# The hidden activations of a routed feed-forward layer transposed by VectorE and a trip through DRAM instead of TensorE

**Profiler page.** The page is one execution under the profiler, slowest core; times in us unless marked ns, Lnnn a source line. Parts: engine busy times, 40 slices in busy tenths (PEclk is TensorE's granted clock), DMA queues, the critical chain, the costliest instruction groups (busy, mean ns, idle before and its releaser), DMA issues.

```text
span 428.8 us, 10531 instructions
## 1 busy us (share of the span) xinstructions
PE 398.6 (93%) x2483; PEld 335.3 (78%) x2484; DVE 213.2 (50%) x582; ACT 207.0 (48%) x452; POOL 251.3 (59%) x247
## 2 busy tenths in 40 slices
PE   6977779789899999999999999999999999999982
PEld 6644447467688888888888888888888888888872
DVE  2555898799353344444433543443344434434441
ACT  1559786546633364256327523573336435723220
POOL 3105678694596459539935963399326953992113
PEclk9998998899899999999999999999999999999998
DMA  8970016404346316414441551145411731122112
GB/s 272 401 304 25 26 53 225 152 21 128 136 134 212 50 26 203 141 25 108 155 130 25 191 152 25 25 122 166 106 25 25 221 123 26 24 33 33 14 15 32
DMA packets 19439, 46.19 MB, mean 108 GB/s; under 512 B 2304, under 2 KB 13696, under 8 KB 16320
## 3 DMA queue, kind: packets, MB, share of 16 engines
q1 hardware_dynamic: 11632, 35.18, 23.7%
q0 software_dynamic: 6528, 9.09, 12.0%
q10 hardware_dynamic: 1248, 1.57, 1.0%
HBM read 37.10 MB, written 9.00 MB: 108 GB/s over the span
## 4 chain that ended last, share of the span: by engine, by line
PE 72%; POOL 5%; DMA 4%; issue 2%; ACT 1%; DVE 1%; POOLq 0%; DVEq 0%
PE att L1084 21%; PE sc L1062 21%; PE qbank L1062 10%; PE misc L1062 10%; PE pT L1072 6%; DMA rows_scratch<-x 3%; POOL dn L491 2%; PE att L1008 2%; ACT gu L682 1%; DMA out<-xT_all,index_out 1%; POOL dn L422 1%; DMA xT_all<-rows_scratch,index_in 1%; POOL xT_all L509 1%; POOL route L469 0%; POOL out L567 0%
## 5 line engine op out<-in xcount | busy, mean ns | idle before, releaser
L567 POOL DMA_INDIRECT out<-xT_all,index_out x34 | 54.6, 1605 | 110.5 <-DVE xT_all L1378 101.3
L1084 PE MATMUL att<-dn,hT 128*128 x816 | 113.7, 289 | 1.5 <-DVE xT_all L1378 1.5
L1084 PEld LDWEIGHTS att<-dn,hT 128*128 128x128 f32 x816 | 101.5, 190 | 1.7 <-issue 1.7
L1062 PE MATMUL sc<-gu,xT 128*128 x408 | 102.1, 399 | 0.0
L1062 PEld LDWEIGHTS sc<-gu,xT 128*128 128x128 f32 x408 | 74.2, 188 | 14.7
L1062 PE MATMUL misc<-gu,xT 128*128 x204 | 81.2, 398 | 2.3 <-DVE xT L1348 1.1
L1062 PE MATMUL qbank<-gu,xT 128*128 x204 | 81.0, 397 | 0.0
L416 POOL TENSOR_TENSOR gu<-wraw,gu 128x2048 f32 (+1 forms) x14 | 64.5, 4623 | 1.6 <-issue 1.5
L1355 DVE TENSOR_TENSOR xT_all<-xT_all,sc 128x512 f32<-128x512 f32 x34 | 23.4, 688 | 84.1 <-ACT xT_all L766 84.1
L766 ACT ACTIVATE xT_all<-misc 128x512 f32<-128x512 f32 x34 | 20.3, 597 | 71.2 <-PE qbank L1062 71.2
L1355 DVE TENSOR_TENSOR xT_all<-xT_all,qbank 128x512 f32<-128x512 f32 x34 | 23.4, 687 | 58.8 <-ACT xT_all L766 58.8
(11 more groups left out here) (202 smaller groups left out, 470.4 us busy)
## 6 DMA issues: line engine op xcount, KB each, us to landing
wraw<-in_gu SPq DMA_DIRECT2D x16, 1024.0 KB, 5.6
wraw<-in_dn SPq DMA_DIRECT2D x8, 1024.0 KB, 5.1
x<-in_x SPq DMA_DIRECT2D x8, 266.0 KB, 12.4
xT_all<-in_xT SPq DMA_DIRECT2D x4, 512.0 KB, 12.1
out<-x SPq DMA_DIRECT2D x8, 256.0 KB, 2.9
rows_scratch<-x SPq DMA_DIRECT2D x3, 532.0 KB, 3.6
out<-xT_all,index_out POOLq DMA_INDIRECT x34, 3.9
rows_scratch<-x SPq DMA_DIRECT2D x2, 266.0 KB, 4.4
```

The source lines that it names most:

```text
L567: nc.gpsimd.indirect_dma_start(out=out_d, out_offset=bass.IndirectOffsetOnAxis(ap=index, axis=0), in_=y[:, r, :], in_offset=None, compute_ ...
L1062: mm = nc.tensor.matmul(bank[2 * hf + n][:, :], xT[:, par, xp, k, :], gu_part(where, wp, k * 2 * I + col, HALF), start=(k == 0 and xp == 0 ...
L1084: mm = nc.tensor.matmul(bank[6][:, 0:D], hT[:, hf, hp, j * P:(j + 1) * P], dn_part(where, wp, (hf * JH + j) * D, D), start=(hf == 0 and j ...
```

**Timings so far.**

- time, median of 3 runs: 433.31 us (431.94 to 433.75)
- profiled execution's own time: 430.82 us
- its span in the trace: 428.8 us
- mean granted TensorE clock: 0.981 of full speed
- TensorE busy (weight loads apart): 398.6 us, 93%
- VectorE busy: 213.2 us, 50%
- ScalarE busy: 207.0 us, 48%
- GpSimd busy: 251.3 us, 59%
- bytes moved by DMA: 46.19 MB, mean 108 GB/s

**Reference program.**

```python
x = x + tanh(g_xattn) * xattn(layernorm(x), ctx_1024, Wq, Wk, Wv, Wo)
# the feed-forward layer
t = layernorm(x).reshape(-1, 256)
probs = softmax(t @ gate_w.T)                  # 8 experts
w, idx = top_k(probs, 2); w = w / w.sum(-1)
for e in range(8):
    g, u = split(t @ gate_up_proj[e].T, 2)     # 1024 each
    acc += combine[:, e] * (silu(g) * u @ down_proj[e].T)
x = x + tanh(g_ffn) * acc
```

**Change tried.**

- The transposes of h by TensorE stay for blocks 0, 1 and from 31 on. For blocks 2 to 30, `turn_blocks` on VectorE turns each 32x32 square of h in place within its quarter of the partitions; SyncE (`send`) writes the block of 512 KB to a scratch in DRAM and reads it back in four DMAs with its quarters exchanged; `take_in` on ScalarE copies what arrived once into the PSUM banks, where `h_low` reads it, and once more as the high part.
- The second matrix of these blocks is applied two blocks behind the first, not one, and both halves of it follow each other.
- SyncE's plain loads of the weights from the seventh piece on are now indirect DMAs of GpSimd, issued behind the subtraction that frees the buffer (`load_behind`). The second matrix of the next expert is split one step later, and each product waits only for the pieces that it reads.
- VectorE waits, ahead of block 2, until all rows of x have been stored, since the buffers of the exchange lie over x. The scatter of the result comes three blocks behind.

```diff
-PAIRS = (FULL - LEAD) // 2
+PAIRS = (FULL - LEAD) // 2 - 2
 HALF = I // 2
 JH = HALF // P
 GU = KC * 2 * I
 DN = (I // P) * D
 RING = 4
 CODES = 8 * (E - 2) + 7
+FIRST_SENT, LAST_SENT = LEAD, FULL - 2
+QUARTERS = 4
+QW = I // QUARTERS
+ARRIVALS = 16 * QUARTERS
...
+    h_d = nc.dram_tensor("h_scratch", (2, P, I), F32, kind="Internal").ap()
...
+        spent = x[:, :, :].rearrange("p t n -> p (t n)")
+        turned = [spent[:, I * q:I * (1 + q)] for q in range(2)]
+        arrived = [spent[:, I * (2 + q):I * (3 + q)] for q in range(2)]
+        assert 4 * I <= NT * XW
...
-            for q in range(5, 3 * E):
-                load_piece(q)
+            load_piece(5)
+
+            def send(s, par, n):
+
+                mine = h_d[par]
+                sp.wait_ge(h_turned, s * 2 - (2 * FIRST_SENT - 2))
+                if n >= 1:
+                    sp.wait_ge(h_in[par], n * ARRIVALS)
+                sp.dma_start(mine[:, :], turned[par]).then_inc(h_out, 16)
+                sp.wait_ge(h_out, s * 16 - 16 * (FIRST_SENT - 1))
+                sp.wait_ge(hT_hi, s * 2 - 2)
+                for q in range(QUARTERS):
+                    sp.dma_start(arrived[par][q * QUAD:(q + 1) * QUAD, :].rearrange("r (a w) -> r a w", a=QUARTERS),
+                                 mine[:, q * QW:(q + 1) * QW].rearrange("(a r) w -> r a w", a=QUARTERS))\
+                      .then_inc(h_in[par], 16)
+
+            for s in range(FIRST_SENT, LAST_SENT + 1):
+                send(s, s % 2, (s - FIRST_SENT) // 2)
...
+            def load_behind(e, p):
+
+                pool.sem_inc(index_settled, 1)
+                nc.gpsimd.tensor_scalar(w_row[:, p:p + 1], w_row[:, p:p + 1], c("w_row_step")[:, p:p + 1],
+                                        c("w_row_last")[:, p:p + 1], ALU.add, ALU.min).then_inc(w_row_ready, 1)
+                pool.wait_ge(w_row_ready, 3 * e + (p + 1))
+                table = (gu_d.rearrange("e p (h n) -> (e p h) n", h=PIECES_GU) if p < 2
+                         else dn_d.rearrange("e p n -> (e p) n"))
+                pool.sem_inc(index_settled, 1)
+                nc.gpsimd.indirect_dma_start(out=wraw[:, p * PIECE:(p + 1) * PIECE], out_offset=None, in_=table,
+                                             in_offset=bass.IndirectOffsetOnAxis(ap=w_row[:, p:p + 1], axis=0))\
+                  .then_inc(w_behind[p], 16)
+
             def split_low(e, p):
 
                 pool.wait_ge(w_hi, 3 * e + (p + 1))
                 where = e & 1
                 nc.gpsimd.tensor_tensor(piece_of(where, 1, p), wraw[:, p * PIECE:(p + 1) * PIECE],
                                         piece_of(where, 0, p), ALU.subtract).then_inc(w_lo, 1)
+                pool.wait_ge(w_lo, 3 * e + (p + 1))
+                load_behind(e, p)
...
             def middle_piece(s):
 
                 v = pool.value_load(tab[0:1, 1, bass.ds(s, 1)], min_val=0, max_val=CODES)
+                with pool.If((v & 2) > 0):
+                    split_low((v >> 3) + 1, 1)
+
+            def end_pieces(s):
+                v = pool.value_load(tab[0:1, 1, bass.ds(s, 1)], min_val=0, max_val=CODES)
                 with pool.If(v > 0):
-                    split_low((v >> 3) + 1, 1)
-
-            def end_pieces(s):
+                    split_low((v >> 3) + 1, 2)
                 v = pool.value_load(tab[0:1, 2, bass.ds(s, 1)], min_val=0, max_val=CODES)
                 with pool.If(v > 0):
-                    for p in range(3):
-                        with pool.If((v & (1 << p)) > 0):
-                            split_low((v >> 3) + 1, p)
+                    split_low((v >> 3) + 1, 0)
+                    with pool.If((v & 2) > 0):
+                        split_low((v >> 3) + 1, 1)
+
+            def behind(s):
+                return () if s < 3 else (3,) if s < FULL else (3, 2) if s == FULL else (2, 1) if s == FULL + 1 else (1,)
 
             def step(s, r, lead=False):
                 if not lead:
                     middle_piece(s)
                 pool.wait_ge(index_kept, s * 2 + 3)
                 here, ahead = (r + 1) % RING, (r + 2) % RING
-                scatter(s - 1, r, index_out[:, r:r + 1])
+                for back in (behind(s) if isinstance(s, int) else (3,)):
+                    q = (r + 1 - back) % RING
+                    scatter(s - back, q, index_out[:, q:q + 1])
...
+                if isinstance(e, int):
+                    act.wait_ge(w_in[p], (e + 1) * 16)
+                else:
+                    act.wait_ge(w_behind[p], (e - 1) * 16)
...
+            def take_in(s, par, n):
+
+                act.wait_ge(h_in[par], (n + 1) * ARRIVALS)
+                by_chunk = arrived[par].rearrange("p (a j c) -> p j a c", a=QUARTERS, j=2 * JH)
+                whole = lambda ap: ap.rearrange("p (j a c) -> p j a c", j=JH, a=QUARTERS)
+                for jh in range(2):
+                    act.wait_ge(hT_split, s * 2 + (jh - 1))
+                    nc.scalar.activation(whole(bank[4 + jh][:, :]), by_chunk[:, jh * JH:(jh + 1) * JH, :, :], ACT.Copy)\
+                      .then_inc(hT_made, 1)
+                for jh in range(2):
+                    act.wait_ge(half_summed if jh == 0 else y_made, s)
+                    nc.scalar.activation(whole(hT[:, jh, 0, :]), by_chunk[:, jh * JH:(jh + 1) * JH, :, :], ACT.Copy)\
+                      .then_inc(hT_hi, 1)
+
             def middle_piece(s):
                 v = act.value_load(tab[0:1, 1, bass.ds(s, 1)], min_val=0, max_val=CODES)
+                with act.If((v & 2) > 0):
+                    split_high((v >> 3) + 1, 1)
+
+            def end_pieces(s):
+                v = act.value_load(tab[0:1, 1, bass.ds(s, 1)], min_val=0, max_val=CODES)
                 with act.If(v > 0):
-                    split_high((v >> 3) + 1, 1)
-
-            def end_pieces(s):
+                    act.wait_ge(y_made, s - 1)
+                    split_high((v >> 3) + 1, 2)
                 v = act.value_load(tab[0:1, 2, bass.ds(s, 1)], min_val=0, max_val=CODES)
                 with act.If(v > 0):
-                    if not isinstance(s, int) or s >= 1:
-                        act.wait_ge(y_made, s)
-                    for p in range(3):
-                        with act.If((v & (1 << p)) > 0):
-                            split_high((v >> 3) + 1, p)
+                    split_high((v >> 3) + 1, 0)
+                    with act.If((v & 2) > 0):
+                        split_high((v >> 3) + 1, 1)
+
+            def sent_step(s, par, n=None):
+                if n is not None:
+                    take_in(s - 2, par, n)
+                gate(s, 0)
+                if n is None and s == FIRST_SENT:
+                    h_high(s - 1, 1)
+                x_high(s + 1, 1 - par)
+                stage(s + 2, par)
+                middle_piece(s)
+                gate(s, 1)
+                end_pieces(s)
 
             def step(s, par):
+                if s == FULL:
+                    take_in(s - 2, par, PAIRS + 1)
                 gate(s, 0)
+                if s == FULL:
+                    h_high(s - 1, 0)
                 h_high(s - 1, 1)
                 x_high(s + 1, 1 - par)
-                if isinstance(s, int):
-                    with act.If(last >= s + 2):
-                        stage(s + 2, par)
-                    with act.If(last < s + 2):
-                        act.sem_inc(x_staged, 1)
-                        act.sem_inc(weights_kept, 1)
-                else:
+                with act.If(last >= s + 2):
                     stage(s + 2, par)
+                with act.If(last < s + 2):
+                    act.sem_inc(x_staged, 1)
+                    act.sem_inc(weights_kept, 1)
                 middle_piece(s)
                 gate(s, 1)
...
-                    pe.wait_ge(w_lo, PIECES_GU if isinstance(s, int) and s < LEAD else (e + 1) * 3)
+                    pe.wait_ge(w_lo, PIECES_GU if isinstance(s, int) and s < LEAD else e * 3 + PIECES_GU)
...
-                if isinstance(s, int) and s == 0 and hf == 0:
-                    pe.wait_ge(w_lo, 3)
+                if hf == 0:
+                    pe.wait_ge(w_lo, 3 if isinstance(s, int) and s < LEAD else e * 3 + 3)
...
-                if hf == 1:
-                    mm.then_inc(y_made, 1)
+                mm.then_inc(y_made if hf == 1 else half_summed, 1)
 
             def expert_of(s):
                 return pe.value_load(tab[0:1, 0, bass.ds(s, 1)], min_val=0, max_val=E - 1)
@@ -1094,18 +1191,47 @@
             def number_of_last():
                 return pe.value_load(last_block[0:1, 0:1], min_val=FULL - 1, max_val=NBLK - 1)
 
-            def step(s, par, read_last=False):
+            def sent_step(s, par, read_last=False):
                 e = expert_of(s)
                 expand(s, par, 0, e)
+                if isinstance(s, int) and s == FIRST_SENT:
+                    e_before = expert_of(s - 1)
+                    transpose_h(s - 1, 1)
+                    contract(s - 1, 0, e_before)
```

(163 more changed lines are left out.)

**Predicted.** TensorE was taken to bound the kernel. From 433.3 us, 21 us were taken off for the transposes of 29 blocks and 2 us added for stalls, VectorE's wait and doubled work: 414 us, range 408 to 431.

**Effect.** New time over old: 1.078, so slower.

The changed kernel took 467.24 us (median of 4 runs, 463.39 to 471.25) against 432.64 us of the kernel before on the same chip: a ratio of 1.078 (95% interval 1.075 to 1.082), 34.6 us slower. The forecast was 414 us.

A forecast was written before the change was run, and what follows sets the result against it.

The forecast's parts named there:

- removing the transposes of h: TensorE, blocks 2 to 30: four transposes per half gone, 0.72 us for each of 29 blocks, 21 us less.
- 18 or so more DMA issues: GpSimd: added issues, some 2 us each with their waits, claimed to lie beside TensorE's path.
- h makes its trip in 7 to 10 us: Exchange through DRAM: out and back in 7 to 10 us, ScalarE wanting h 10 to 12 us after the second turn.
- such stalls: ScalarE waiting for late h where weights travel too; with VectorE's wait and block 32's doubled work, 2 us added.
- the doubled work at block 32: Extra work at block 32, within the 2 us added for stalls and VectorE's wait ahead of block 2.
- The share of the DMA engines: DMA engines, 1.05 MB more per block: h needs 2.9 us of each, share rising from 0.40 to about 0.76.
- ScalarE's added copies and VectorE's turns: Per block, two more ScalarE copies of 0.59 us and two VectorE turns of 0.68; both engines stay well under 8.75 us.
- The way to the slower side: Readback in 1 KB pieces at half rate: step 10 us, not 9.47, 15 us more, 448 us; chance of slower 0.15.

**Why the prediction was wrong.**

The kernel became 34.6 us slower because its weights are gathered by GpSimd. With the loads put back on SyncE, and all the rest of the change kept, it took about 431 us instead of 467; with GpSimd's loads alone put into the kernel before, 453.3 us instead of 432.6. That it came out no faster than before even then is due to the traffic of the exchange: with the loads on SyncE and the exchange cut to a few KB the kernel took 407.5 us (one run). GpSimd works through one stream of instructions in order: for an expert of four blocks three subtractions of 4.6 us, three loads of 2.7 us, four scatters and four gathers of x, and between them its sequencer's table reads, branches and issues. That is 43.5 us in the changed kernel, where TensorE needs 34.5, and of it GpSimd is shown busy for only 29.8. The gather of x stands in this stream behind the weights, so x comes late, worst once for each expert, and TensorE pauses (a block of 16.25 us after one of 8.62) and then runs at a lower clock for a while. Over the 18 blocks between two of ScalarE's splits of the second matrix (at 165.83 and 350.42 us) a block takes 10.26 us on average. With each gather of weights cut to 32 KB and GpSimd's instructions kept the kernel still took 461.4 us. Whether the same stream with the gathers of x issued ahead of the weights would do better was not run.

The steps of the prediction, one by one:

- TensorE bounds the kernel before, and removing the transposes of h takes a block from 9.47 to about 8.75 us. Right, and the gain was put a little low: blocks of the changed kernel in which TensorE doesn't pause take 8.6 us, and with the weights loaded by SyncE and the exchange cut to a few KB the kernel took 407.5 us, 23.4 us less than before, where 21 had been forecast. That the starts of the groups, not their durations, were read was right: 29 x 1.2 us would have given 35.
- GpSimd gets 18 or so more DMA issues of some 2 us each, which lie beside the path. This is the step that failed and made the kernel slower. They are 21 at 2.7 us, so the price of one was nearly right, but it was never added to the stream that it joins. The busy share before, 27.51 of 40 us, was taken for its load. It leaves out what the sequencer does between GpSimd's operations, which in the changed kernel puts scatters 6.6 us apart even where only one gather lies between them, and it averages over blocks with weights and without. Three loads add 8.1 us to each expert while TensorE's time for its four blocks falls by 3.4 us.
- h makes its trip in 7 to 10 us and mostly arrives in time; 2 us for such stalls, the wait ahead of block 2 and the doubled work at block 32. The size was wrong by far; by this step alone the kernel would have been no faster than before. With the weights loaded by SyncE behind the readbacks and the full exchange ScalarE waited 80.2 us for h, and the kernel took about 431 us against 407.5 us with the exchange cut to a few KB: some 24 us, the whole gain of the removed transposes. The share of the DMA engines had been put at 0.76 and reached 0.64 to 0.81 in that run. Two things were wrong. ScalarE was put at wanting h 10 to 12 us after the second turn; it was ready after 8.3 us (median of 29 blocks in that run), and took h after 12.4. And a share of three quarters, a mean over blocks with and without weights, was taken for enough: writes of h were waited for up to 10.2 us, and one trip from the issue of the write to ScalarE's first copy, in a stretch in which the share was 0.86, took 10.1 us. Whether the length of a single trip or the meeting with the weights costs more was not separated.
- ScalarE's added copies and VectorE's turns fit. Right: 0.59 to 0.62 us and 0.71 us each, and 1 or 2 us at most for all of it without the traffic.
- The way to the slower side was named as slow readbacks that fill the DMA engines, 448 us. That is a real cost, but not the cause of this result: with the exchange cut to a few KB and GpSimd's loads kept the kernel still took 457.6 us (one run).

The two costs don't add up. On top of the 407.5 us the traffic of the exchange alone costs about 24 us, GpSimd's loads alone about 50 (457.6), both together about 60 (467.2). Where x comes late, h has time to arrive: ScalarE's wait for h is 22.2 us in the changed kernel, against 80.2 with the weights loaded by SyncE. So the exchange adds only some 10 of its 24 us where GpSimd's loads are in place.

The Trainium skill, on the page "DMA: Bandwidth & Descriptors", section "Anatomy of one DMA — SWDGE (gpsimd) path", puts a transfer issued by GpSimd at about 2.0 us plus its bytes divided by 436e3. By that a gather of 32 KB would take an estimated 2.1 us and one of 1 MB 4.4; here they landed in 2.5 us, and in 6.7 to 6.9 with the exchange beside it (5.5 to 6.1 with it cut to a few KB), longer than that estimate. The same page says in "SWDGE vs HWDGE vs iDMA" that GpSimd computes such descriptors in software; the trace agrees in that a gather shows 1.07 us of GpSimd's time, as much for 32 KB as for 1 MB.

**What to carry to other kernels.**

Before work is handed to an engine that "is only 60% busy", write down its instructions in order over one period, with what its sequencer does between them and the waits that follow from the order, and compare that period with the one of the bounding engine after the change. A change that speeds the bounding engine up takes slack from every other one at the same time. A transfer of which the mean share fits can still be late for single blocks; price its lateness by one trip in the busiest stretch, not by the mean, and read from the timeline when its reader will be ready for it.

**What the runs showed that was not expected.**

- GpSimd's price of an indirect gather did not depend on its bytes: 1.07 us of issue for 1 MB and for 32 KB, and the kernel with the small ones was only 4 to 6 us faster (one run). The index step of one column with its waits cost more than the issue: from the end of the subtraction (208.98) to the issue of the gather (210.44) 1.46 us pass.
- TensorE's pauses cost twice. In the changed kernel the busy time of TensorE did not fall (398.4 us for 398.6) although the kernel has 232 matmuls fewer; with the weights loaded by SyncE and the exchange cut to a few KB, without the pauses, it was 373.4 us at a mean granted clock of 0.983. In the changed kernel twelve matmuls behind one pause of 3.38 us took 5.26 us instead of 3.00, at a granted clock of 0.54.
